# Sums of squares of an FFN section: pairs of tiles added on VectorE, four ones-matmuls on TensorE in place of eight

## The edit

Before the variance matmuls, VectorE now adds the squares of tiles 2p and 2p+1 in place, in bf16 (`paired`, p from 0 to 3); `variance` sums these four tiles. The three first pairs of half 0 stand ahead of VectorE's copies of half 1, its fourth behind the first copy. Three pairs of half 1 stand between the copies of half 1, right behind copies 2, 4 and 6, and the fourth in the next section (in block 2 behind the last `rest`). GpSimd's squares are as before.

```
@@ -218,8 +218,8 @@
         v_b1, v_nm, v_er, v_s1, v_x2, v_s2, v_x2n = (sem(n) for n in (
             "v_b1", "v_nm", "v_er", "v_s1", "v_x2", "v_s2", "v_x2n"))
         v_wv, v_mw, v_cen, v_ws = (sem(n) for n in ("v_wv", "v_mw", "v_cen", "v_ws"))
-        v_y, v_z, v_h, v_lo, v_mv, v_s3, v_o = (sem(n) for n in (
-            "v_y", "v_z", "v_h", "v_lo", "v_mv", "v_s3", "v_o"))
+        v_y, v_z, v_h, v_lo, v_mv, v_s3, v_o, v_sp = (sem(n) for n in (
+            "v_y", "v_z", "v_h", "v_lo", "v_mv", "v_s3", "v_o", "v_sp"))
 
         a_wc, a_ln, a_rs, a_pt, a_vp, a_exp = (sem(n) for n in ("a_wc", "a_ln", "a_rs", "a_pt", "a_vp", "a_exp"))
         a_raw, a_rs1, a_lnb, a_rs2 = (sem(n) for n in ("a_raw", "a_rs1", "a_lnb", "a_rs2"))
@@ -767,13 +767,13 @@
                     else:
                         t.wait_ge(v_y, s1(gg, b) + m + 1)
 
-                def variance(g, b, e, m):
+                def variance(g, b, e, p):
                     k = c1(g, b, e)
-                    t.wait_ge(g_sq, k + m + 1)
-                    if m == 0 and k:
+                    t.wait_ge(v_sp, k // 2 + p + 1)
+                    if p == 0 and k:
                         t.wait_ge(a_ln, ln_before(g, b, e))
-                    mm = t.matmul(VAR, lhsT=onesm[:], rhs=sl(gT[e], m, 512), start=(m == 0), stop=(m == NJ - 1))
-                    if m == NJ - 1:
+                    mm = t.matmul(VAR, lhsT=onesm[:], rhs=sl(gT[e], 2 * p, 512), start=(p == 0), stop=(p == 3))
+                    if p == 3:
                         mm.then_inc(p_var, 1)
 
                 def weights_there(l):
@@ -799,10 +799,15 @@
                             mm = t.matmul(LIN[u % 3], lhsT=wt(wl, j, m), rhs=hb(e, j),
                                           start=(j == 0), stop=(j == NJ - 1))
                         mm.then_inc(p_l1, 1)
-                        if m < 2 and before is not None:
-                            variance(*before, 6 + m)
-                        if m >= 2:
-                            variance(g, b, e, m - 2)
+                        if m == 0 and before == (0, 0, 0):
+                            variance(*before, 2)
+                        if m == 1 and before is not None:
+                            variance(*before, 3)
+                        if (g, b, e) == (0, 0, 0):
+                            if m >= 6:
+                                variance(g, b, e, m - 6)
+                        elif m in (3, 5, 7):
+                            variance(g, b, e, m // 2 - 1)
                         if g == 0 and b == 0 and (e, m) == (0, 5):
                             turn(NT - 2)
                         if g == 0 and b == 0 and (e, m) == (1, 1):
@@ -844,8 +849,8 @@
                                 t.matmul(bank, lhsT=gT[e][:, j * 512 + ss * 128:j * 512 + (ss + 1) * 128],
                                          rhs=W[5][:, j * 1024 + h * 512:j * 1024 + (h + 1) * 512],
                                          start=(j == 0), stop=False)
-                            if ss == 0 and before is not None:
-                                variance(*before, 6 + h)
+                            if ss == 0 and h and before is not None:
+                                variance(*before, 3)
                             for o in range(4 * h, 4 * h + 4):
                                 dst = row_bank(f)[:, o * 128:(o + 1) * 128]
                                 t.matmul(dst, lhsT=hTb[e][:, ss * 1024 + o * 128:ss * 1024 + (o + 1) * 128],
@@ -1071,6 +1076,13 @@
                     v.tensor_scalar(out=sl(yS[1], m, 512), in0=LIN[u % 3], scalar1=b1c[:, b * NJ + m:b * NJ + m + 1],
                                     scalar2=None, op0=ALU.add).then_inc(v_y, 1)
 
+                def paired(g, b, e, p):
+
+                    k = c1(g, b, e)
+                    v.wait_ge(g_sq, k + 2 * p + 2)
+                    v.tensor_tensor(out=sl(gT[e], 2 * p, 512), in0=sl(gT[e], 2 * p, 512),
+                                    in1=sl(gT[e], 2 * p + 1, 512), op=ALU.add).then_inc(v_sp, 1)
+
                 def scaled(g, b, e, j):
                     ya = sl(yS[e], j, 512)
                     v.wait_ge(a_rstd, c1(g, b, e) // 8 + 1)
@@ -1128,8 +1140,14 @@
                         if b == 0 and g:
                             row_out(g - 1, 1, 2)
                             row_out(g - 1, 1, 3)
+                        for p in range(3):
+                            paired(g, b, 0, p)
                         for m in range(NJ):
                             take(g, b, m)
+                            if m == 0:
+                                paired(g, b, 0, 3)
+                            if m in (2, 4, 6):
+                                paired(g, b, 1, m // 2 - 1)
                             for j in SPREAD[m]:
                                 scaled(g, b, 0, j)
                             if b == 2 and m >= 5:
@@ -1138,12 +1156,15 @@
                         if b < 2:
                             for m in range(NJ):
                                 update(g, b, 0, m)
+                                if m == 0:
+                                    paired(g, b, 1, 3)
                                 if 1 <= m < 5:
                                     scaled(g, b, 1, 2 * m - 2)
                                     scaled(g, b, 1, 2 * m - 1)
                             for m in range(NJ):
                                 update(g, b, 1, m)
                         else:
+                            paired(g, b, 1, 3)
                             row_stats(g, 0, 0)
                             for j in range(NJ):
                                 scaled(g, b, 1, j)
```

## What the kernel has to compute

```
h = layernorm(x)                      # x: 4096 x 1024 per core
for blk in range(3):
    y = qlora_linear(h, w[2*blk])     # 1024 x 1024
    mu = mean(y); var = mean(square(y - mu))
    y = gelu((y - mu) * rsqrt(var + eps) * gamma + beta)
    h = qlora_linear(y, w[2*blk+1]) + h
out = x + layernorm(h)
```

## Baseline

| profiled execution, slowest core | |
|---|---|
| its own time, span | 1681.86 us, 1680.3 us |
| spans of the eight cores | 1670.5 to 1680.3 us |
| TensorE (PE) busy | 1583.6 us (94%) |
| VectorE (DVE) busy | 997.7 us (59%) |
| ScalarE (ACT) busy | 820.0 us (49%) |
| GpSimd (POOL) busy | 603.6 us (36%) |
| `variance` matmuls (L775) | 192 |
| squares (L558) of half 0, of half 1 | 1062 ns, 1282 ns each |
| gelu (L1325) of half 0, of half 1 | 814 ns, 809 ns each |
| granted TensorE clock, mean of the core | 0.987 |

### Profiler output for the unedited kernel

One profiled execution on the slowest core, in us unless ns is written; L12 is line 12 of the kernel. 1 busy time (PEld: TensorE's weight loads), 2 busy tenths in 40 slices (PEclk: granted clock), 3 DMA queues, 4 the chain that ended last, 5 costly groups with the idle time before them and its releaser, 6 DMA issues.

```text
span 1680.3 us, 29109 instructions; the slowest of 8 cores (1670.5 to 1680.3 us)
## 1 busy us (share of the span) xinstructions
PE 1583.6 (94%) x8816; PEld 767.2 (46%) x8816; DVE 997.7 (59%) x1817; ACT 820.0 (49%) x1405; POOL 603.6 (36%) x692
## 2 busy tenths in 40 slices
PE   5999999999988999989998999999999999999997
PEld 2454455555544444444443444444444444444444
DVE  1775634456665666757775653953666643954648
ACT  4571404535542443524477554554554554644545
POOL 0000000005686786876512353043341443143440
PEclk9999999999999999999999999999999999999999
DMA  8693300215775775664545200420006000240004
GB/s 252 177 270 82 87 1 14 76 51 154 221 194 168 207 225 145 191 182 149 167 159 170 99 26 1 134 93 0 26 26 201 1 26 0 77 150 1 26 17 160
DMA packets 66630, 185.16 MB, mean 110 GB/s; under 512 B 14640, under 2 KB 15024, under 8 KB 66480
## 3 DMA queue, kind: packets, MB, share of 16 engines
q1 hardware_dynamic: 37296, 108.66, 20.1%
q0 software_dynamic: 24576, 57.87, 12.8%
q10 hardware_dynamic: 4608, 16.78, 3.5%
HBM read 136.17 MB, written 48.23 MB: 110 GB/s over the span
## 4 chain that ended last, share of the span: by engine, by line
PE 60%; DMA 11%; DVE 11%; issue 8%; POOL 5%; ACT 3%; DVEq 1%; SPq 0%; POOLq 0%; ACTq 0%
PE PQf L799 11%; DMA sct<-scT 7%; PE AV L717 6%; PE PQf L820 6%; PE AV L645 6%; PE AV L799 6%; PE AV L680 4%; PE PQf L680 3%; POOL tw L533 3%; PE AV L820 3%; PE AV L775 2%; PE PQf L670 2%; PE AV L670 2%; DVE xr L1080 2%; DMA qwt<-qwT 2%
## 5 line engine op out<-in xcount | busy, mean ns | idle before, releaser
L717 PE MATMUL AV<-RK,ptr 128*128 128x512 bf16 x1056 | 253.9, 382 | 2.3 <-ACT xr L1283 2.2
L558 POOL TENSOR_TENSOR gTA<-yA 128x512 bf16<-128x512 f32 x96 | 101.6, 1062 | 351.4 <-ACT yA L1241 351.4
L1275 ACT COPY ptr<-PT 128x512 bf16<-128x512 bf16 (+3 forms) x144 | 78.8, 547 | 255.4 <-PE PT L706 255.4
L487 POOL DMA_DIRECT2D qwt<-qwT x96 | 58.5, 609 | 391.8 <-PE AV L717 391.8
L558 POOL TENSOR_TENSOR gTB<-xr 128x512 bf16<-128x512 f32 x96 | 122.0, 1282 | 95.8 <-DVE xr L1071 90.9
L533 POOL TENSOR_TENSOR tw<-tw,sct 128x512 f32<-128x512 f32 x96 | 127.8, 1332 | 45.4 <-DMA sct<-scT 36.7
L717 PEld LDWEIGHTS AV<-RK,ptr 128*128 128x128 bf16 x1056 | 98.0, 99 | 96.7 <-issue 6.9
L1071 DVE TENSOR_SCALAR xr<-PQf,b1c 128x512 f32<-128x512 f32 x64 | 47.5, 742 | 132.9 <-PE PQf L799 132.9
L680 PE MATMUL PQf<-RK,qT 128*128 128x512 bf16 (+3 forms) x528 | 120.6, 372 | 4.9 <-DVE SR L977 3.9
L680 PE MATMUL AV<-RK,qT 128*128 128x512 bf16 (+3 forms) x528 | 120.0, 370 | 2.2 <-DVE SR L977 1.9
L799 PE MATMUL PQf<-hTbA,RK 128*128 128x512 bf16 x512 | 121.2, 382 | 0.0
(11 more groups left out here) (199 smaller groups left out, 3016.9 us busy)
## 6 DMA issues: line engine op xcount, KB each, us to landing
qwt<-qwT POOLq DMA_DIRECT2D x96, 256.0 KB, 4.3
sct<-scT POOLq DMA_DIRECT2D x96, 256.0 KB, 5.4
xr<-x ACTq DMA_DIRECT2D x32, 512.0 KB, 6.1
xr<-x SPq DMA_DIRECT2D x32, 512.0 KB, 4.8
x2s<-xr SPq DMA_DIRECT2D x32, 512.0 KB, 3.5
h0s<-x2nT SPq DMA_DIRECT2D x32, 256.0 KB, 4.6
xtD<-x2s SPq DMA_DIRECT2D x16, 512.0 KB, 5.2
out<-hTfA SPq DMA_DIRECT2D x16, 512.0 KB, 5.3
```

Of the source, the lines that this page charges most:

```text
L558: g.tensor_tensor(out=sl(gT[e], m, 512), in0=ya, in1=ya, op=ALU.mult).then_inc(g_sq, 1)
L717: mm = t.matmul(AV1[:, h * 512:(h + 1) * 512], lhsT=ptr[:, (k % 2) * 512 + b * 128:(k % 2) * 512 + (b + 1) * 128], rhs=val(c, b, h), start ...
L1275: a.copy(out=ptr[:, (k % 2) * 512:(k % 2) * 512 + w * 128], in_=PT[y % 2][:, 0:w * 128]).then_inc(a_pt, 1)
```

## Forecast, written ahead of the run

TensorE was taken to bound the FFN, together with a gapless VectorE stretch in half 1. Blocks 0 and 1 (+2 us) and block 2 (+7 us) gave +9 us, trimmed a little to 1684 us, range 1664 to 1700 us.

## Measured

The kernel now needs 0.74% more time.

The changed kernel takes 1692.8 us (median of eight runs), beside 1679.68 us for the kernel before (median of eight as well). Some runs of either kernel (two of the eight here, 1857.18 and 1795.23 us) ran at a lower TensorE clock on four or on all of the cores; the medians count them, the ratios leave them out. The ratio is 1.0074, 95% interval 1.0056 to 1.0093: slower by 12 us.

What follows compares the result with a forecast made beforehand.

Steps and rivals of the forecast that it cites:

- The matmuls removed: Four ones-matmuls fewer in each of 24 sections, 0.22 us of TensorE each: 21 us if all were on the path.
- The price of an addition: On VectorE, 0.4 to 0.6 us each; two of three wait 0.3 us; half 0's scalings end 1.8 to 2.4 us later.
- the slack: Before the second linear reads half 0's last gelu: 0.7 us, leaving 1.1 to 1.7 us lost per block.
- a block 0 or 1: Loss in the full stretch against 1.1 us gained outside: 0 to +0.6 us, eight times, +2 us.
- Block 2: No slack, as TensorE already waits 2.0 us for the last gelu: about +1.8 us, four times, +7 us.
- the fourth pair: In block 2, behind the rests on VectorE: adds about 0.8 us to a TensorE wait of up to 1.3 us.
- a little off: Taken from the sum of +9 us, as the additions may be short, to predict 1684 us.

## Review

### Why the prediction was nearly right, and which terms were mis-sized

The FFN runs through twelve blocks, three in each of four groups of tokens. In a block TensorE does the first linear (lin1) for half 0 and for half 1 of the tokens, then the second linear (lin2, in block 2 `last`) for both; in that time VectorE copies the tiles of half 1 and scales those of half 0.

The forecast was 1684 us (1664 to 1700), a little slower, because VectorE has no free time between the scalings of half 0 and the second linear. The time is 1692.8 us, 12 us slower than before.

**The main cause, shown.** The additions of half 1 stand in a stretch of VectorE's queue that was full, and that sets when half 0's gelu and half 1's variance are ready. With TensorE's eight sums left for half 1 and pairs for half 0 alone, the kernel took 0.9958 of the time before; with both, 1.0074. Half 1's pairs cost 19.5 us. In the trace of block 1 the stretch grew from 10.26 to 12.42 us, and lin1 of half 1 from 15.80 us (the kernel with no additions) to 17.90 us: the 2.1 us come through whole. When TensorE's sums were moved back so that it did not wait for pairs, the stretch stayed 12.42 us, and in block 1, at a full clock, the four sections took 60.74 us against 60.87: the wait went to the gelu.

**The matmuls removed.** They were counted as 21 us at most, 0.22 us each. With the additions left out 17 us were gained (ratio 0.9899). In lin1 of half 1 only 0.22 of 0.86 us counted, as TensorE then waits for squares (10.2 us in 22 waits).

**The price of an addition.** It was taken as 0.4 to 0.6 us, with 0.3 us of waiting for a square in two of three, 1.8 to 2.4 us per block in all. The sum was right (2.16 us), but by luck. Alone an addition takes 0.42 us, and 0.33 us of the queue; the second and the third wait 0.34 us for a square and then take 1.18 and 1.17 us beside another. From start to start the three put 3.36 us into the stretch. Scalings gave 1.20 us of it back: two of them took 2.31 us before, beside a square, and 1.28 us now, when no square runs, and the last took 0.86 and now 0.68 us. The forecast had neither the meeting nor this return. The Trainium skill, "SBUF — State Buffer", section "SBUF: two separate sides", says that a VectorE instruction with two SBUF inputs and a GpSimd instruction that reads SBUF exclude each other on a shared pair of ports for the whole instruction. The trace agrees: GpSimd's square started first, and the addition ends 0.3 us after it. The wait on square 3 led to this meeting, as GpSimd goes on to square 4, whose copy is done, before the addition that square 3 releases has started. The Trainium skill, "VectorE: DVE Perf Modes", section "The perf-mode tier table", gives tensor_tensor in bf16 twice the rate of float32, for 2048 elements; the rows here, with 512, have 0.42 us against 0.68 us, less than twice for a whole instruction.

**The step that failed: the slack.** The prediction let 0.7 us of slack before the gelu's reader absorb part of the delay, and came to 0 to +0.6 us for a block 0 or 1. Block 1 lost 1.0 us (59.85 to 60.87 us over its four sections). The slack absorbed nothing: the sum of the third pair stands ahead of the second linear in TensorE's queue, and waits for an addition that itself stands ahead of the last scaling. The delay reached TensorE through that matmul, before the gelu was asked for.

**Block 0 was taken for block 1.** It lost 1.56 us (61.39 to 62.95 us), because the gain of 0.65 us in lin1 of half 0 is missing there: 16.64 us became 16.54, where without additions it became 15.26. The first addition of a group waits 2.00 us for GpSimd's second square, with VectorE idle, and takes 1.18 us beside the third; TensorE waits 1.9 us for it.

**Block 2 was overrated.** 1.8 us of loss were forecast, 1.0 us measured (71.41 to 72.41 us). lin1 of half 1 and the first half of `last` together grew by 1.8 us, the lower end of what was forecast; but the fourth pair, for which 0.8 us were added, cost TensorE a wait of 0.40 us in place of the 1.24 us that it had there for a square, as TensorE came later. The two waits, before and after:

```profile
1252.91 0.38 PE L775 MATMUL AV<-gTB,onesm 128*128 128x512 bf16 x1 [1.24 <-POOL gTB L558]
...
1260.76 0.38 PE L775 MATMUL AV<-gTB,onesm 128*128 128x512 bf16 x1 [0.40 <-DVE gTB L1083]
```

Together the forecast had 2 us for blocks 0 and 1 and 7 us for block 2; measured are 4 x (1.56 + 1.02) = 10.3 us and 4 us, if the first group is taken like the other three (the whole FFN grew by 13.6 us). The first is the term that was mis-sized, and the second, too large by 3 us, hid a part of it. Taking "a little off", from 1687 us to 1684 us, since the additions might be short, went the wrong way. The clock has little part in the loss: on the profiled core it was 0.66 between 1255 and 1260 us, in block 2, where before the change it was 1.00 in the windows from 1245 to 1260 us; but half of TensorE's busy time at half clock, the most that this can cost, is 4.9 us over the FFN against 3.4 us before, a difference of 1.5 us.

### What to carry to other kernels

A matmul taken from a busy TensorE is worth its 0.22 us only where TensorE is the limit; before work is moved to an engine that is 59% busy on the mean, look at the stretch that it lands in, which here was full. Half of this change, the half whose additions fell into idle VectorE time, gained 7 us; the other half lost 19.5 us. And a wait of TensorE's queue that goes away when an instruction is moved is gained only if the chain that it waited on has become shorter: here moving the sums gave 0.1 us in block 1, where the clock stayed full.

### What the runs showed of the hardware

A VectorE addition of two bf16 tiles (128 x 512) took 0.42 us alone and 1.17 us when it met a GpSimd square; two float32 scalings took 1.28 us alone and 2.31 us beside squares.

The granted clock of TensorE fell to half, 1.2 in place of 2.4 GHz, behind some waits and not behind others like them. With the sums later, a wait of 2.4 us came with a mean clock of 0.83 over a window of 10 us in block 0, and left the clock at 1.00 in block 1. With the additions of half 1 behind the last copy, waits of 1.07 and 0.70 us, one shortly behind the other, came with 0.66 over 5 us on core 1 in block 0, and left it at 1.00 on core 6; waits of 3.65 and 2.38 us in block 2 came with 0.52 over 5 us. In the changed kernel TensorE's waits of 0.26, 1.55 and 0.81 us are spread over 10 us of lin1, and the clock stayed at 1.00 there in block 1. Over the FFN half clock cost at most 4.9 us in the changed kernel, 16.4 us with the sums later and 14.5 us with the additions later. What in the two reorderings brings the clock down was not tested by itself.
